# Quad-sized loads, moves and stores for the second and the last pair of an attention kernel

### What is the reference?

```python
# x: (2048, 64, 128) fp32; Wq, Wk, Wv, Wr: (128, 128) fp32
q = jnp.einsum('bmd,de->bme', x, Wq)
k = jnp.einsum('bmd,de->bme', x, Wk)
v = jnp.einsum('bmd,de->bme', x, Wv)
r = jnp.einsum('bmd,de->bme', x, Wr)
scores = jnp.einsum('bme,bne->bmn', q, k)
alphas = jax.nn.softmax(scores, axis=2)
new_e = jnp.einsum('bmn,bne->bme', alphas, v)
return jax.nn.relu(r + new_e)
```

### What does the change do?

Pair 1 is loaded by quads (eight transfers of 64 KB in place of four of 128 KB), with a semaphore for its first quad. TensorE's products of quad 1 of pair 0 go between the two t of pair 1; those of quad 0 of the last pair go into the step before, ahead of its scores; ScalarE's copies follow, and at the start ScalarE rounds quad 0 of pair 1 after the second t. The last pair's v moves and stores go by quads, and the last copy of the transposed probabilities goes ahead of the sums y of the pair before. One more filler matmul (`keep_warm`) stands at the start.

```diff
+        def last(n):
+            return isinstance(n, int) and n == PAIRS - 1
+
+        def quads(n):
+            return [(c, c + 1) for c in range(C)] if last(n) else [(0, C)]
+
+        def products(n, r):
+            if isinstance(n, int) and n < 1:
+                return [(0, 0, n + 1)], []
+            if isinstance(n, int) and n >= PAIRS:
+                return [], []
+            early = [(n + 1, (r + 1) % R, 0)] if last(n + 1) else []
+            return [] if last(n) else [(n, r, 0)], [(n, r, 1)] + early
...
-            load_quad(0, range(2), x_first)
-            load_quad(1, range(Q), x_loaded[0])
-            for n in range(1, R):
+            load_quad(0, 0, range(2), x_first[0])
+            load_quad(0, 1, range(Q), x_loaded[0])
+            load_quad(1, 0, range(Q), x_first[1])
+            load_quad(1, 1, range(Q), x_loaded[1])
+            for n in range(2, R):
                 load(n, n)
...
                 if exists(n):
-                    swap_v(n, r)
+                    for c, end in quads(n):
+                        swap_v(n, r, c, end)
                 if exists(n - 2):
-                    store(n - 2, (r - 2) % R)
+                    for c, end in quads(n - 2):
+                        store(n - 2, (r - 2) % R, c, end)
...
             last.then_inc(w_t_ready, 1)
+            keep_warm(1)
...
                 if scored:
                     project_t(n + 1, (r + 1) % R, 0)
-                if exists(n) and past(n, 1):
-                    product(n, r, 0)
-                elif not past(n, 0):
-                    product(0, 0, 0)
+                for job in ahead:
+                    product(*job)
                 if attended:
                     transpose_p(n - 1, (r - 1) % R)
                 if scored:
                     project_t(n + 1, (r + 1) % R, 1)
-                if exists(n):
-                    product(n, r, 1, await_quarters)
-                else:
+                for job in behind:
+                    product(*job, await_quarters if job is behind[-1] else None)
+                if not behind:
                     await_quarters()
...
-                if exists(n + 2):
+                if exists(n + 2) and past(n, 0):
                     round_x(n + 2, (r + 2) % R, 0)
...
                 if exists(n + 1):
                     copy_t(n + 1, (r + 1) % R, 1)
+                if not past(n, 0):
+                    round_x(1, 1, 0)
                 if exists(n + 2):
                     round_x(n + 2, (r + 2) % R, 1)
...
+                if last(n - 1):
+                    copy_pt(n - 1, (r - 1) % R)
                 if exists(n - 2):
                     add_residual(n - 2, (r - 2) % R, 0)
                     add_residual(n - 2, (r - 2) % R, 1)
-                if exists(n - 1):
+                if exists(n - 1) and not last(n - 1):
                     copy_pt(n - 1, (r - 1) % R)
```

More of the change, by code:

```diff
@@ L99, in recommender_self_attention @@
         w_lo_ready = sem("w_lo_ready")
-        x_first = sem("x_first")
+        x_first = [sem(f"x_first_{n}") for n in range(2)]
         x_loaded = [sem(f"x_loaded_{s}") for s in range(R)]
@@ L155, in load, with load_quad @@
                                  x_blocks[n, q]).then_inc(x_loaded[r], 16)
-            def load_quad(c, qs, loaded):
+            def load_quad(n, c, qs, loaded):
                 for q in qs:
-                    sp.dma_start(x_in[q * S:(q + 1) * S, 0, c].rearrange("i (n j) -> i n j", j=S),
-                                 x_blocks[0, q][:, c * T * Q:(c + 1) * T * Q]).then_inc(loaded, 16)
+                    sp.dma_start(x_in[q * S:(q + 1) * S, n, c].rearrange("i (n j) -> i n j", j=S),
+                                 x_blocks[n, q][:, c * T * Q:(c + 1) * T * Q]).then_inc(loaded, 16)
             def reload(n, r):
@@ L165, in reload, with swap_v, store @@
                 load(n, r)
-            def swap_v(n, r):
-                sp.wait_ge(prod_copied, n * 2 * C + 2 * C)
+            def swap_v(n, r, c, end):
+                sp.wait_ge(prod_copied, (n * C + end) * 2)
                 for e in range(2):
-                    sp.dma_start(v_swapped[e * M:(e + 1) * M, r].rearrange("p c h d -> p c (h d)"),
-                                 ev[(1 - e) * M:(2 - e) * M, r, :, 1, e].rearrange("p c h d -> p c (h d)"))\
+                    sp.dma_start(v_swapped[e * M:(e + 1) * M, r, c:end].rearrange("p c h d -> p c (h d)"),
+                                 ev[(1 - e) * M:(2 - e) * M, r, c:end, 1, e].rearrange("p c h d -> p c (h d)"))\
                       .then_inc(v_moved[r], 16)
-            def store(n, r):
-                sp.wait_ge(y_ready, n * C + C)
-                sp.dma_start(out_chunks[n], y_out[:, r].rearrange("p c h e d -> p (c h e) d"))\
+            def store(n, r, c, end):
+                sp.wait_ge(y_ready, n * C + end)
+                sp.dma_start(out_chunks[n][:, c * T:end * T], y_out[:, r, c:end].rearrange("p c h e d -> p (c h e) d"))\
                   .then_inc(y_stored[r], 16)
@@ L193, in _ @@
             for s in range(R):
-                sp.wait_ge(y_stored[s], 16 * len(range(s, PAIRS, R)))
+                sp.wait_ge(y_stored[s], 16 * sum(len(quads(n)) for n in range(s, PAIRS, R)))
         @block.tensor
@@ L258, in await_attend @@
                 pe.wait_ge(pt_copied, n + 1)
-                pe.wait_ge(v_moved[r], k * 32 + 32)
+                pe.wait_ge(v_moved[r], k * 32 + 32 * len(quads(n)))
                 if past(n, 1):
@@ L285, in step @@
                 scored, attended = exists(n + 1), exists(n - 1)
+                ahead, behind = products(n, r)
                 def await_quarters():
@@ L318, in _ @@
                 act.dma_start(x_in[q * S:(q + 1) * S, 0, 0].rearrange("i (n j) -> i n j", j=S),
-                              x_blocks[0, q][:, 0:T * Q]).then_inc(x_first, 16)
+                              x_blocks[0, q][:, 0:T * Q]).then_inc(x_first[0], 16)
             for n, w in enumerate((Wr, Wv)):
@@ L370, in step @@
                     exponentials(n, r)
-                if exists(n + 2):
+                if exists(n + 2) and past(n, 0):
                     round_x(n + 2, (r + 2) % R, 0)
[L373 to L377, removed]
+                for job in ahead:
+                    for h in range(2):
+                        copy_prod(*job, h)
                 if exists(n + 1):
                     copy_t(n + 1, (r + 1) % R, 1)
+                if not past(n, 0):
+                    round_x(1, 1, 0)
                 if exists(n + 2):
                     round_x(n + 2, (r + 2) % R, 1)
-                if exists(n):
-                    copy_prod(n, r, 1, 0)
-                    copy_prod(n, r, 1, 1)
+                for job in behind:
+                    for h in range(2):
+                        copy_prod(*job, h)
                 if exists(n - 2):
@@ L393, in transpose_x @@
             def transpose_x(n, k, r, c):
-                if not past(n, 1) and c == 0:
-                    dve.wait_ge(x_first, 64)
-                elif c == 0 or not past(n, 1):
+                if not past(n, 2) and c == 0:
+                    dve.wait_ge(x_first[n], 64)
+                elif c == 0 or not past(n, 2):
                     dve.wait_ge(x_loaded[r], k * 64 + 64)
```

### What did one profiled run look like?

One profiled execution on the slowest core, in us unless ns is written; L12 is line 12 of the kernel. 1 busy time (PEld: TensorE's weight loads), 2 busy tenths in 40 slices (PEclk: granted clock), 3 DMA queues, 4 the chain that ended last, 5 costly groups with the idle time before them and its releaser, 6 DMA issues.

```text
span 923.9 us, 35614 instructions
## 1 busy us (share of the span) xinstructions
PE 906.3 (98%) x12568; PEld 816.6 (88%) x12568; DVE 672.6 (73%) x1155; ACT 724.5 (78%) x1413; POOL 474.8 (51%) x518
## 2 busy tenths in 40 slices
PE   8799999999999999999999999999999999999996
PEld 7799989998998998999899898899989989899995
DVE  4477777777767777777777777777777777777764
ACT  5578878887887887788788788778878878887885
POOL 4355554554555555455455545545555554554551
PEclk9899999999999999999999999999999999999998
DMA  9798988988998898888889889889889988988835
GB/s 146 142 194 186 197 182 194 186 181 190 191 186 182 194 185 181 193 187 183 188 192 185 183 194 186 181 192 189 184 185 193 185 182 193 187 181 191 185 105 149
DMA packets 703128, 168.42 MB, mean 182 GB/s; under 512 B 538752, under 2 KB 703104, under 8 KB 703104
## 3 DMA queue, kind: packets, MB, share of 16 engines
q1 hardware_dynamic: 701616, 167.76, 86.5%
q10 hardware_dynamic: 1488, 0.33, 0.2%
HBM read 67.37 MB, written 67.11 MB: 146 GB/s over the span
## 4 chain that ended last, share of the span: by engine, by line
PE 96%; SPq 3%; DMA 1%; ACT 0%; issue 0%; DVE 0%
PE s_ps L252 15%; PE att_ps L269 14%; PE prod L234 13%; PE prod L239 13%; PE prod L235 13%; PE t_ps L221 9%; PE t_ps L223 6%; PE t_ps L222 6%; PE pt_ps L280 6%; SPq L154 2%; DMA v_swapped<-ev 1%; SPq L160 0%; SPq L171 0%; ACT y_out L356 0%; DVE y_pre L434 0%
## 5 line engine op out<-in xcount | busy, mean ns | idle before, releaser
L475 POOL TENSOR_TENSOR xt_lo<-xt,xt_hi 128x512 fp32r<-128x512 f32 x255 | 327.7, 1285 | 364.8 <-ACT xt_hi L331 364.8
L239 PE MATMUL prod<-w_hi,xt_lo 128*128 128x256 f32 x1024 | 288.8, 282 | 4.7 <-DMA v_swapped<-ev 4.7
L337 ACT COPY t_sb<-t_ps 128x512 f32<-128x512 f32 x256 | 150.4, 587 | 178.9 <-PE t_ps L223 178.9
L234 PE MATMUL prod<-w_hi,xt_hi 128*128 128x256 f32 x1024 | 289.4, 283 | 0.0
L235 PE MATMUL prod<-w_lo,xt_hi 128*128 128x256 f32 x1024 | 288.5, 282 | 0.0
L343 ACT COPY ev<-prod 128x512 f32<-128x512 f32 x512 | 275.7, 594 | 6.0 <-PE prod L239 5.5
L405 DVE TENSOR_REDUCE row_max<-s_ps 128x8 f32<-128x512 f32 x128 | 88.5, 692 | 217.5 <-PE s_ps L252 217.5
L234 PEld LDWEIGHTS prod<-w_hi,xt_hi 128*128 128x128 f32 x1024 | 193.8, 189 | 23.0 <-ACT ev L343 0.4
L235 PEld LDWEIGHTS prod<-w_lo,xt_hi 128*128 128x128 f32 x1024 | 194.0, 189 | 6.3
L239 PEld LDWEIGHTS prod<-w_hi,xt_lo 128*128 128x128 f32 x1024 | 194.5, 190 | 4.9 <-issue 4.9
L482 POOL TENSOR_TENSOR p_norm<-probs,row_inv 128x256 f32<-128x256 f32 x256 | 151.5, 612 | 73.2 <-DVE row_inv L422 73.2
(11 more groups left out here) (33 smaller groups left out, 871.7 us busy)
## 6 DMA issues: line engine op xcount, KB each, us to landing
out_dram<-y_out SPq DMA_DIRECT2D x128, 512.0 KB, 3.4
x_in<-in_r_x_dram SPq DMA_DIRECT2D x508, 128.0 KB, 3.0
v_swapped<-ev SPq DMA_DIRECT2D x256, 128.0 KB, 2.4
x_in<-in_r_x_dram SPq DMA_DIRECT2D x6, 64.0 KB, 2.9
x_in<-in_r_x_dram ACTq DMA_DIRECT2D x2, 64.0 KB, 2.3
w_in<-in_L_rec_Wk_dram ACTq DMA_DIRECT2D x1, 64.0 KB, 2.1
w_in<-in_L_rec_Wq_dram SPq DMA_DIRECT2D x1, 64.0 KB, 2.3
w_in<-in_L_rec_Wr_dram ACTq DMA_DIRECT2D x1, 64.0 KB, 2.8
```

The source lines that it names most:

```text
L234: pe.matmul(prod[:, h, e], xh, w_hi[:], start=True, stop=False)
L239: last = pe.matmul(prod[:, h, e], xl, w_hi[:], start=False, stop=True)
L475: pool.tensor_tensor(xt_lo[:, r, c], xt[:, r, c], xt_hi[:, r, c], ALU.subtract).then_inc(xt_lo_ready, 1)
```

### What were the times without the change?

| | before |
|---|---|
| time, median of 3 (lowest to highest) | 921.99 us (921.53 to 922.38) |
| the profiled execution: time / span | 925.75 / 923.9 us |
| busy, share of the span: PE, ACT, DVE, POOL | 98%, 78%, 73%, 51% |
| shares of the chain that ended last | PE 96%, SyncE's queue 3%, DMA 1% |
| mean GB/s moved while DMA was active | 182 |
| ReLU of one quad (L356), mean | 645 ns |
| store of one pair, 512 KB, issue to landing, median | 3.4 us |

### What was expected?

TensorE was taken to set the pace in the middle, so only the two ends counted: 922.0 + 0.7 (start) + 0 (end, net) = 922.7 us, range 920.9 to 924.9.

### Faster or slower?

The edit hardly moved the run time (+0.34%).

| | before | after |
|---|---|---|
| time, median (lowest to highest) | 922.02 us (921.05 to 922.38, 6 runs) | 924.87 us (924.05 to 926.17, 6 runs) |
| ratio after / before | | 1.0034, 95% interval 1.0021 to 1.0047 |
| profiled execution: time / span | 925.75 / 923.9 us | 924.05 / 922.2 us |

The kernel became 0.34% slower, about 2.9 us. The two profiled executions stand the other way round, and must not be compared by their spans: that of before is 2.1 us longer than the longest of 29 other executions of the same kernel, timed later (918.2 to 921.8 us). What can be compared is each stretch.

A forecast was written before the change was run, and what follows sets the result against it.

The forecast's parts named there:

- The middle is TensorE's, and only the ends count: Middle of the kernel: TensorE is 98% busy and the change touches nothing there, so only start and end count.
- The new order of work at the start is swallowed by TensorE's stop before the attention of pair 0: Start: reordered PE and ACT work lies ahead of TensorE's 4.7 us stop, so up to 4.7 us gained is swallowed.
- The extra loads ahead of the first move of v: Start, SyncE's queue: four more issues before pair 0's move, 4.1 us of loads where 3.4 us were; 0.7 us lost.
- Its products still end where they did: End: the half-sized last move's products end unchanged, so the last pair's attention starts about 0.3 us later.
- Half-sized last moves and stores win about 0.3 us: End: half-sized last store and earlier first half win back perhaps half a ReLU pass, 0.3 us of 645 ns.
- The strongest way I had named for a slower end: Both ends: extra issues cost 2.0 us, pair 126's delayed store about 1 us, giving 925.0 us; slower by over 0.2%: 0.25.

### Why was the prediction wrong?

The kernel became 0.34% slower, 924.87 us for 922.02; I had forecast 922.7 us and most likely no difference beyond 0.2%. Two causes, one at each end, made the loss. At the start the quad loads delayed the first move of v: alone they cost 1.4 us, and I had put them at 0.7. At the end the last attention started 1.4 us later: the changed end alone cost 2.2 us, and I had put it at zero.

**The middle is TensorE's, and only the ends count: right.** From 40 to 895 us TensorE was busy without a gap in both traces, at full clock.

**The new order of work at the start is swallowed by TensorE's stop before the attention of pair 0: right.** The whole start alone took 923.5 us and its loads alone 923.3, against 921.9 before; the order, the rounding and the filler matmul make no difference that can be measured between the two.

**The extra loads ahead of the first move of v: right mechanism, but the term was half of what it should have been.** I had put it at 0.7 us, as eight 64 KB issues at 0.51 us against four 128 KB issues at 0.86. The issues of 64 KB took about what I assumed (14 in 7.41 us, 0.53 each), but 0.86 was the mean over all 24 loads, and it holds the long ones further back, such as a single issue of 2.62 us. The four loads in question filled the queue of the kernel before from 4.33 to 7.26 us, only 0.73 us each, so the loads behind them went out 1.4 us later with the change (8.66 us) and not 0.7. And I let the bytes, which are the same, count as no further loss. Yet at one 64 KB issue per 0.53 us the queue cannot feed the DMA engines: with the quad loads they moved 137 GB/s between 5 and 10 us, with the old ones 177, and the 0.2 MB missed there was still missing at 24 us.

The first move of v was issued at 24.2 to 24.9 us in three traces with the quad loads, and TensorE's stop was 4.1 to 4.9 us; with the old loads it was 23.3 to 23.7 us and 3.1 to 3.6 in three traces, but 25.0 and 4.7 in the profiled execution of before, which was 3.7 us above its median. The loads by quads alone made the kernel 1.4 us slower (ratio 1.0020, 1.0010 to 1.0030). With the first move also put ahead of the reloads that stood before it, the kernel took 921.2 us and the loss was gone (ratio 0.9998, 0.9989 to 1.0007): the place of the move in the queue sets the stop. Whether the same step would also quicken the kernel with the old loads was not tried.

A longer stop also costs clock: TensorE was granted half its clock (0.50, 1.2 GHz of 2.4) for 6.8 us in the three traces with a stop of 4.7 us or more, and for 3.4 us in the five with a stop of 4.1 us or less. Between one trace of each kind, the quad loads alone and the old loads, TensorE went on 1.4 us later after the stop and lost another 0.9 us behind it. On the clock, the Trainium skill (TensorE: Matmul & The Clock Gate, "What's actually happening") says that the array falls to half rate when it has been idle and returns to full rate under work; the trace agrees, with the 0.50 in and behind the stop. On the loads, the Trainium skill (DMA: Bandwidth & Descriptors, "Measured") shows, for transfers issued in another way than here, the share of the peak rate rise with the size of a transfer; the trace agrees in direction with its 137 and 177 GB/s, though here it is the spacing of the issues that one sees.

**"Its products still end where they did", so that the attention of the last pair starts only 0.3 us later: this step failed, in two places.** With the whole end changed and the old start the kernel took 924.1 us, 2.2 us more than before (ratio 1.0021, 1.0008 to 1.0035). The attention of the last pair started 1.4 us later against a fixed mark, the issue of the first move of v of pair 125: 17.2 us behind it instead of 15.8. That is what the span lost by the medians (921.5 us for 920.1); the other 0.8 us lay outside the span, and why stays open.

- One quad's products ahead of the last scores delay those scores (by 1.7 us against the mark), and with them VectorE's maximum and shift (the first steps of the softmax), which stand ahead of its copy of pair 126's probabilities. TensorE holds the last matmul of the last pair's products for that copy. So these products end later, 12.7 us behind the mark instead of 11.9, and so do their copy and the last move of v, which I had taken as fixed. The last probabilities came 0.9 us later too, about as I had forecast. Taking the early products out again, with the quad moves and stores kept and the copy in its old place, brought the time from 922.8 to 921.2 us. The traces account for 0.9 us of these 1.6 (16.0 to 15.2 us behind the mark); the rest is within what the medians scatter.
- The copy of the last pair's probabilities was put ahead of the sums of pair 126 (attention plus r). I had counted only that this delays a store. But those sums free the PSUM tile that the attention of pair 127 writes, so the attention waits for them. With the copy behind the sums again the kernel took 922.8 us instead of 924.1, and the attention started 1.1 us earlier against the mark. It was then 0.3 us later than in the kernel before, the size I had named, but by luck: the half-sized last move won back 0.6 us of what the held products cost. The earlier copy was not tried without the early products.

**Half-sized last moves and stores win about 0.3 us: not contradicted.** Alone they took 921.2 us for 921.9 (ratio 0.9995, 0.9985 to 1.0005), a difference within the noise, and the last attention stood 0.6 us nearer to the mark. In the trace that gain is the half-sized move's, which took 2.05 us behind its issue instead of 2.40 to 2.52, and not the stores', from which I had forecast it: from the last attention to the end of the span it took 7.7 us, no less than the 6.9 to 7.9 of the old end. The two reorderings beside it cost 2.9 us (921.2 to 924.1).

The two parts add up within their intervals: 1.0019 for the start and 1.0021 for the end make 1.0040, against 1.0034 (1.0021 to 1.0047) for the whole.

The strongest way I had named for a slower end, 925.0 us by 2.0 us of issues and 1 us of stores, came near the time, but half by luck: the first part measured 1.4 to 1.6 us and not 2.0, the second was not the stores but the wait for PSUM and the held products.

### What carries over to other kernels?

Before an engine's work is reordered at the end of a pipeline, list for every moved item what it frees (PSUM and SBUF tiles) and not only what it produces: the moved copy here held back sums whose PSUM tile the next matmul needed. Splitting a transfer makes its first part come earlier (the half-sized last move took 2.05 us for 2.4 to 2.5), but when everything later waits its turn in the same issuing queue, more issues of the same bytes can starve the DMA engines (137 GB/s for 177 here), and everything later in that queue moves back. Take the cost of an issue from the very issues that are replaced, not from a mean over a group with long outliers.

### What did the runs show of the hardware beyond that?

In each of the eight traces one load issue, begun between 15.4 and 17.0 us, held SyncE's queue for 1.4 to 2.8 us where its neighbours took 0.6 to 1.2. In the kernel before it took 2.6 us, and the DMA engines then ran nearly empty; the traffic of 18 to 20 us:

```profile
DMA packets 550, 0.07 MB, mean 34 GB/s; under 512 B 550, under 2 KB 550, under 8 KB 550
```

A single packet of the instruction queue, of about 0.02 MB, lies within 15 to 18 us of each trace. That it causes the hold was not tested.

Executions of the kernel before scatter by 3.6 us (919.98 to 923.56 us, 29 runs), more than the change costs, and the stop before the attention of pair 0 was between 3.1 and 4.7 us in traces with the same start. A trace of one execution is no measure of a difference of 0.3%. With the end alone changed, 1.8 to 3.2 us of the time lay outside the span, where executions of the kernel before had 1.8 to 1.9; why was not settled.
